# Second experts: results stored in tile order and gathered by token in two parts, in place of results scattered to their tokens

### Which function is being tuned?

```python
scores = softmax(flat @ router_w.T + router_bias)
topk_scores, topk_idx = top_k(scores, 4)
topk_scores = topk_scores / topk_scores.sum(-1)
h = silu(einsum('nd,ehd->neh', flat, gate_w)) * einsum('nd,ehd->neh', flat, up_w)
expert_out = einsum('neh,edh->ned', h, down_w)
sel = take_along_axis(expert_out, topk_idx[:, :, None], axis=1)
out = (sel * topk_scores[:, :, None]).sum(axis=1)
out = out + silu(flat @ sgate_w.T) * (flat @ sup_w.T) @ sdown_w.T
x = layernorm(x + out)
```

### What does the change do?

Results are stored in tile order with plain DMAs, one for each group. The two batches of a part have tiles of their own: 96 tiles for each part, with the padding of 32 experts in each, so 192 tiles in 48 groups. For each token and choice the row of its result is computed (`dense_rows`, VectorE), and GpSimd fetches the rows by 128 indirect gathers of 128 rows, 64 for each part when its groups are stored, four in flight. VectorE multiplies by the gate and adds in one operation. The rows that are scattered lose the two extra columns, and with them the second copy of x. All eight halves of the shared branch run behind the groups, and the last stage is merged into this one. The order of a group on TensorE changes too: the second transpose comes one group late, the down product two.

```diff
-    for n in range(GROUPS):
-        if n == HELD:
-            for k in range(K1):
-                scatter_rows(k)
-        pool.wait_ge(y_done, n + 1)
-        for t in range(FT):
-            spaced.start(out=G.expert_out1, out_offset=bass.IndirectOffsetOnAxis(
-                ap=place_to[:, n * FT + t:n * FT + t + 1], axis=0), in_=y[n % Y_RING][:, t, :], ...)
+    for i in range(HALVES):
+        if i % BATCH == 0:
+            wait_kept(pool, (i // BATCH + 1) * PART_GROUPS)
+        if i % 2 == 0:
+            pool.wait_ge(S.dense_done, i // 2 + 1)
+        if i >= GOT_RING:
+            pool.wait_ge(got_read, 2 * (i - GOT_RING + 1))
+        for t in range(HALF_TILES):
+            for k in range(K1):
+                at = i * HALF_TILES + t
+                gathers.start(out=got[i % GOT_RING][:, t, k, :], out_offset=None, in_=G.expert_out1[i // BATCH],
+                              in_offset=bass.IndirectOffsetOnAxis(ap=G.dense1[:, at, k:k + 1], axis=0), ...)
+        for power in POWERS_BEHIND.get(i, ()):
...
+def store(n):                                                       # ScalarE's queue
+    act.wait_ge(y_done, n + 1)
+    part, m = divmod(n, PART_GROUPS)
+    act.dma_start(G.expert_out1[part][m * FT * P:(m + 1) * FT * P, :].rearrange("(t p) c -> p t c", p=P),
+                  y[n % RING][:]).then_inc(kept[n % RING], 16)
...
+def dense_rows(dve, S, order, b):
+    G, wide = S.G, [P, TB * K1, E1]
...
+    order.mark(dve.tensor_tensor(S.is_expert, G.iota_eb[:, None, :].to_broadcast(wide),
+                                 chosen[:, :, None].to_broadcast(wide), ALU.is_equal))
...
+    order.mark(dve.tensor_tensor(S.moved, S.is_expert, S.delta[:, b // 2, None, :].to_broadcast(wide), ALU.mult))
...
+    order.mark(dve.tensor_reduce(S.move[:], S.moved, AX.X, ALU.add))
...
+def emit_sums(i, q):                                                # VectorE
+    wait_landed(dve, got_landed, (i * HALF_TILES + 2 * q + 2) * K1)
+    for k in range(K1):
+        for t in (2 * q, 2 * q + 1):
+            at = i * HALF_TILES + t
+            last = dve.scalar_tensor_tensor(out=acc[:, at, :], in0=got[i % GOT_RING][:, t, k, :],
+                                            scalar=G.gate1[:, at, k:k + 1],
+                                            in1=acc[:, at, :] if k else G.x_rows[:, at, :], op0=ALU.mult, op1=ALU.add)
...
 for n in range(GROUPS):                                              # TensorE
...
-    emit_gu(n)
-    emit_piece(n, "a")
+    emit_group(n)
     if n:
-        emit_y(n - 1)
+        emit_hT(n - 1)
     if n + 1 < GROUPS:
         emit_xT(n + 1)
-    emit_piece(n, "b")
-    emit_hT(n)
-    emit_piece(n, "c")
+    if n >= 2:
+        emit_y(n - 2)
...
+for i in range(HALVES):
+    for c in range(HC1):
+        emit_chunk(i, c)
+        if c == 0 and i == 0:
+            emit_y(GROUPS - 1)
+        elif c == 0:
+            emit_out(i - 1)
+emit_out(HALVES - 1)
...
+SUMS_BESIDE_GROUPS = {34: (0, 0), 36: (0, 1), 39: (1, 0), 41: (1, 1), 44: (2, 0), 46: (2, 1)}
+SUMS_BESIDE_CHUNKS = {(0, 1): (3, 0), (0, 3): (3, 1), (3, 1): (4, 0), (3, 3): (4, 1),
+                      (5, 1): (5, 0), (5, 3): (5, 1), (7, 1): (6, 0), (7, 3): (6, 1)}
```

More of the change, by code:

```diff
@@ L1409, in scatter_args, with wait_rows, emit_clear_ends @@
     return dict(out=G.sorted1, out_offset=bass.IndirectOffsetOnAxis(ap=G.to_row1[:, b * TB + t, k:k + 1], axis=0),
[L1410 to L1420, removed]
+                in_=S.x(b)[:, t, :], in_offset=None, bounds_check=ROWS1 - 1)
+def wait_rows(pool, S, b, k):
+    if k == 0:
         pool.wait_ge(S.scaled[1], (b + 1) * TB)
[L1422 to L1425, removed]
+    if k == 0 and b == BATCH // 2:
+        pool.wait_ge(S.ends_cleared, E1 * 16)
     pool.wait_ge(S.rows_ready, b * K1 + k + 1)
-    pool.tensor_copy(source[:, :, PLACE_AT], G.place_of1[:, k, tiles(b)]).then_inc(S.placed, 1)
-    pool.tensor_copy(source[:, :, GATE_AT], G.gate1[:, tiles(b), k]).then_inc(S.placed, 1)
-    pool.wait_ge(S.placed, 2 * (b * K1 + k + 1))
+def emit_clear_ends(nc, sp, G, S, part, first, last):
+    for e in range(first, last, 8):
+        _, at = nc.values_load_multi_w_load_instructions(
+            S.end_row[0:1, part, e:min(e + 8, last)], engines=(mybir.EngineType.SP,), min_val=0, max_val=E1 * REGION - P,
+            skip_runtime_bounds_check_because="a region holds one row for each token and two tiles more")
+        for row in at:
+            sp.dma_start(G.sorted1[bass.ds(row, P), :], G.blank[:]).then_inc(S.ends_cleared, 16)
 def emit_scatter1(pool, S, b, k, t):
-    pool.indirect_dma_start(oob_is_err=False, **scatter_args(S, b, k, t)).then_inc(S.scattered[k % 2], 16)
+    pool.indirect_dma_start(oob_is_err=False, **scatter_args(S, b, k, t)).then_inc(S.scattered[b // 2], 16)
 def measure(dve, S, order, x, b, y):
@@ L1522, in choose @@
     order.ready()
-    order.mark(dve.tensor_copy(S.top_at_f[:], S.top_at[:, :, 0:K1]))
+    order.mark(dve.tensor_copy(S.G.chosen1[:, tiles(b), :], S.top_at[:, :, 0:K1]))
     yield
@@ L1588, in pick, with part_tiles @@
         order.ready()
-        order.mark(dve.tensor_reduce(S.row[:], S.picked[:], AX.X, ALU.add))
+        order.mark(dve.tensor_reduce(G.row1[:, tiles(b), k], S.picked[:], AX.X, ALU.add))
         yield
         order.ready()
-        dve.tensor_copy(G.to_row1[:, tiles(b), k], S.row[:]).then_inc(S.rows_ready, 1)
+        dve.tensor_copy(G.to_row1[:, tiles(b), k], G.row1[:, tiles(b), k]).then_inc(S.rows_ready, 1)
         yield
         dve.wait_ge(S.rows_ready, b * K1 + k + 1)
[L1597 to L1608, removed]
+PART_TILES = 2 * SEQ * K1 // P + E1
+def part_tiles(dve, S, order, part):
+    tiles_now = S.tiles[:, part, 0:E1]
+    first = S.start0 if part == 0 else S.start_b
+    order.mark(dve.tensor_tensor(S.tiles_f[:], S.start[:], first[:], ALU.subtract))
     yield
     order.ready()
-    order.mark(dve.tensor_scalar(S.tiles_i[:], S.tiles_f[:], float(P - 1 if last else 0), None, ALU.add))
+    order.mark(dve.tensor_scalar(S.tiles_i[:], S.tiles_f[:], float(P - 1), None, ALU.add))
+    dve.tensor_copy(S.end_row[:, part, :], S.start[0:1, :]).then_inc(S.ends_done, 1)
     yield
@@ L1616, in tile_table @@
     order.ready()
-    order.mark(dve.tensor_copy(S.tiles_f[:], S.tiles_i[:]))
+    order.mark(dve.tensor_copy(tiles_now, S.tiles_i[:]))
     yield
     order.ready()
-    order.mark(dve.tensor_tensor(S.tiles_f[:], S.tiles_f[:], taken[:, 0:E1], ALU.subtract))
-    order.mark(dve.tensor_tensor(S.skipped[:], taken[:, 1:E1 + 1], taken[:, 0:E1], ALU.subtract))
-    order.mark(dve.tensor_tensor(S.first_row[:], S.G.iota_p[:, 0:1], taken[:, 0:1], ALU.add))
+    if part == 0:
+        order.mark(dve.scalar_tensor_tensor(out=S.start_b[:], in0=tiles_now, scalar=float(P), in1=S.start0[:],
+                                            op0=ALU.mult, op1=ALU.add))
+        yield
+        order.ready()
+        dve.wait_ge(S.ends_done, 1)
+        order.mark(dve.tensor_copy(S.start[:], S.start_b[:]))
+        yield
+        order.ready()
+def tile_table(dve, S, order, part):
+    tiles_now, earlier = S.tiles[:, part, 0:E1], S.tiles[:, 0, :]
+    table, delta = S.table[:, part, :], S.delta[:, part, :]
+    first = S.start0 if part == 0 else S.start_b
+    order.mark(dve.tensor_scalar(S.skipped[:], tiles_now, -1.0, float(REGION // P), ALU.mult, ALU.add))
+    order.mark(dve.tensor_tensor_scan(S.ends[:], S.G.ones[:, 0:E1], tiles_now, 0.0, ALU.mult, ALU.add))
     yield
     order.ready()
[L1625 to L1629, removed]
+    if part:
+        order.mark(dve.tensor_tensor(S.skipped[:], S.skipped[:], earlier[:, 1:E1 + 1], ALU.add))
+        yield
+        order.ready()
+        order.mark(dve.tensor_tensor(S.skipped[:], S.skipped[:], earlier[:, 0:E1], ALU.subtract))
+        yield
+        order.ready()
     order.mark(dve.tensor_scalar(S.compared[:], S.ends[:], S.G.iota_p[:, 0:1], None, ALU.is_le, ALU.add,
                                  accum_out=table[:, 0:1]))
+    order.mark(dve.tensor_tensor(S.tiles_f[:], S.ends[:], tiles_now, ALU.subtract))
     yield
@@ L1637, in tile_table @@
     order.mark(dve.tensor_reduce(table[:, 1:2], S.compared[:], AX.X, ALU.add))
-    if not last:
-        order.mark(dve.tensor_scalar(S.taken_ends[:, 1:E1 + 1], S.ends[:], float(PHASE_TILES[which]), None, ALU.min))
+    order.mark(dve.tensor_tensor(delta, S.tiles_f[:], first[:], ALU.subtract))
     yield
     order.ready()
-    order.mark(dve.tensor_tensor(table[:, 1:2], table[:, 1:2], S.first_row[:], ALU.add))
-    if not last:
-        order.mark(dve.tensor_tensor(taken[:, 0:E1], taken[:, 0:E1], S.taken_ends[:, 1:E1 + 1], ALU.add))
+    order.mark(dve.tensor_tensor(table[:, 1:2], table[:, 1:2], S.G.iota_p[:, 0:1], ALU.add))
     yield
     order.ready()
-    if not last:
-        order.mark(dve.tensor_tensor(taken[:, 0:E1], taken[:, 0:E1], S.taken_ends[:, 0:E1], ALU.subtract))
+    if part:
+        order.mark(dve.tensor_tensor(table[:, 1:2], table[:, 1:2], earlier[:, 0:1], ALU.add))
```

(183 more changed lines are left out.)

451 lines of the change are left out of this document (140 added, 311 removed).

### What did one profiled run look like?

One profiled execution on the slowest core, in us unless ns is written; L12 is line 12 of the kernel. 1 busy time (PEld: TensorE's weight loads), 2 busy tenths in 40 slices (PEclk: granted clock), 3 DMA queues, 4 the chain that ended last, 5 costly groups with the idle time before them and its releaser, 6 DMA issues. The chain is left out here.

```text
span 1427.6 us, 20365 instructions
## 1 busy us (share of the span) xinstructions
PE 1084.4 (76%) x6899; PEld 629.4 (44%) x6899; DVE 794.2 (56%) x2116; ACT 520.4 (36%) x816; POOL 508.4 (36%) x542
## 2 busy tenths in 40 slices
PE   5762148932799999989899989988689778766636
PEld 3652125721244344544344444433566656555313
DVE  4666730032867777777878786784273333323206
ACT  1430012413056456645565644645422212111103
POOL 3110044236315301531045302424455655556623
PEclk8985558975589999979999998998899979999858
DMA  3117003322213111321213232331443132221035
GB/s 103 59 60 144 1 26 86 118 48 68 79 43 91 47 36 44 83 55 36 58 39 100 53 89 76 86 111 61 135 115 103 42 99 71 75 74 36 29 113 181
DMA packets 90466, 106.23 MB, mean 74 GB/s; under 512 B 16931, under 2 KB 69932, under 8 KB 87334
## 3 DMA queue, kind: packets, MB, share of 16 engines
q1 hardware_dynamic: 76934, 78.49, 19.7%
q0 software_dynamic: 13072, 25.90, 6.5%
q10 hardware_dynamic: 360, 0.59, 0.1%
HBM read 63.29 MB, written 37.95 MB: 71 GB/s over the span
## 5 line engine op out<-in xcount | busy, mean ns | idle before, releaser
L2092 DVE TENSOR_REDUCE maxima<-psum 128x1 f32<-128x512 f32 (+4 forms) x624 | 391.1, 644 | 130.9 <-PE psum L1913 70.1
L2031 ACT ACTIVATE probs<-psum 128x1024 f32<-128x1024 f32 (+3 forms) x384 | 300.8, 809 | 299.1 <-PE psum L1928 225.3
L116 POOL DMA_INDIRECT expert_out<-g_y,g_place x160 | 155.2, 970 | 113.0 <-issue 71.5
L1908 PE MATMUL psum<-ka,qa 75*128 75x512 bf16 (+3 forms) x528 | 168.0, 351 | 25.5 <-DVE maxima L2092 14.3
L1941 PE MATMUL psum<-probs,v_wide 128*32 128x512 f32 (+3 forms) x1536 | 173.8, 526 | 0.0
L1924 PE MATMUL psum<-qa,ka 78*128 78x512 bf16 (+3 forms) x528 | 148.5, 345 | 3.8 <-ACT probs L2031 2.4
L1366 POOL DMA_INDIRECT w_gu<-expert_out,to_row x64 | 65.3, 1020 | 163.7 <-ACT probs L2031 103.2
L1928 PE MATMUL psum<-mask_k,ident_b 128*128 128x128 bf16 x512 | 107.0, 228 | 0.0
L1908 PEld LDWEIGHTS psum<-ka,qa 75*128 75x128 bf16 x528 | 47.2, 99 | 130.6 <-DVE maxima L2092 99.3
L2528 DVE TENSOR_TENSOR g_y<-psum,g_gate 128x512 f32<-128x512 f32 x40 | 27.5, 687 | 125.5 <-DMA expert_out<-g_y,g_place 118.5
L1913 PE MATMUL psum<-mask_q,ident_b 128*128 128x128 bf16 x512 | 96.0, 235 | 0.0
(11 more groups left out here) (339 smaller groups left out, 1793.4 us busy)
## 6 DMA issues: line engine op xcount, KB each, us to landing
g_rows<-sorted SPq DMA_DIRECT2D x160, 65.0 KB
qa<-q_steps SPq DMA_DIRECT2D x30, 192.0 KB
ka<-k_steps SPq DMA_DIRECT2D x10, 576.0 KB
w<-in_W SPq DMA_DIRECT2D x16, 256.0 KB
w_gu<-in_gu SPq DMA_DIRECT2D x4, 1024.0 KB
w_gu<-expert_out SPq DMA_DIRECT2D x8, 512.0 KB, 6.7
q_steps<-w_gu SPq DMA_DIRECT2D x12, 256.0 KB
k_steps<-w_gu SPq DMA_DIRECT2D x12, 256.0 KB
```

The source lines that it names most:

```text
L116: self.pool.indirect_dma_start(oob_is_err=False, **transfer).then_inc(self.landed[u], 16)
L1908: mm = pe.matmul(bank[:, h * width:(h + 1) * width], qa[b][0:ROWS_MAX, h0 + h, qt * P:(qt + 1) * P], ka[b][0:ROWS_MAX, h0 + h, seg * HALF: ...
L2031: act.activation(probs[k % PRING][:, 2 * pair:2 * pair + 2, 0:w], PS[:, 2 * pair:2 * pair + 2, 0:w], ACT.Exp).then_inc(exps, 1)
L2092: dve.tensor_reduce(maxima[:, seg, h0:h0 + heads, qt], bank[:, 0:heads * width].rearrange("p (h k) -> p h k", h=heads), AX.X, ALU.max).the ...
```

### How long did it take before?

| what | number |
|---|---|
| median of 3 plain runs | 1413.29 us |
| the profiled execution: its time, its span | 1429.92 us, 1427.6 us |
| TensorE busy | 1084.4 us (76%), 6899 instructions |
| VectorE busy | 794.2 us (56%) |
| ScalarE busy | 520.4 us (36%) |
| GpSimd busy | 508.4 us (36%) |
| multiplication by the gates (L2528, VectorE, 40 times): busy, idle before it | 27.5 us, 125.5 us, of which 118.5 us until an indirect store had landed |

### What happened to the run time?

The edit cost 3.5% of the run time.

The kernel became slower: 1463.71 us median (1454.3 to 1474.19, 10 runs) against 1416.62 us before (10 runs), ratio 1.0352, 95% interval 1.0301 to 1.0402. The profiled execution has a span of 1464.4 us.

What follows compares the result with a forecast made beforehand. Groups near TensorE's pace, then the shared branch, were to bound the stretch: 1016 + 250 + 107 + 12 = 1385 us against a span of 1427.6 us, 43 us less; from 1413.29 us, 1370 us, between 1338 and 1403.

Steps and rivals of the forecast that it cites:

- the overlap: Second experts and shared branch: both parts' gathers were to run beside other work, adding nothing to the span.
- fall beside the groups: The first part's gathers run while the groups of four tiles run; no time was added for them.
- fit: GpSimd's 64 gathers of the second part, 91 us, run beside the shared branch's eight halves, 107 us.
- The price of a gather: GpSimd's time for one indirect gather, taken from the earlier indirect stores: 0.970 us plus idle time, 1.42 us.
- Taking the indirect stores out of the groups: Second experts: groups, before one every 7.5 us, should run near TensorE's 4.6 us; 5.2 us was put on one.
- the 250 us that I gave them: Second experts: 48 groups, instead of 40 because of padding, at 5.2 us each.
- 1016 us: Start of the first group of the second experts, taken from the profile before; the forecast span counts from it.
- 107 + 12 = 119 us: Behind the groups: eight shared-branch halves at 13.3 us, 107 us, then 12 us for the last half's sum, moments, norm and store.
- The way to the other side: Slower case, chance 0.08: engine waits keep groups at 6.5 us, gathers take 2 us; span 1468 us, about 1453 us measured.

### Why was the prediction wrong?

It was forecast that the change brings 1413 to 1370 us; it took 1463.7 us.

**The main cause.** While GpSimd issues indirect gathers back to back, one each 1.30 us, TensorE gets hardly anything done: it is busy 1.29 of 20 us in the middle of such a run. With the 128 gathers made plain loads of the same size (of consecutive rows, not of the tokens' rows), issued by the same engine at the same places, the kernel took 1344.8 us (one run); issued by SyncE 1346.3 us (four runs). With the gathers left as they are but bounded so that they move next to nothing it took 1466.0 us (one run). So indirect gathers in this place cost about 1463.7 - 1344.8 = 119 us, by being issued as indirect ones and not by their bytes. Between the profiled executions of the changed kernel and of the one with plain loads, 121.3 us in all, it can be told where: the groups' starts span 296.6 us against 221.7 us (75 us), and from the last group's start to the end it takes 161.1 us against 117.5 us (44 us); the first group starts 2.8 us later.

**The step that failed.** It is the overlap: the prediction let the first part's gathers "fall beside the groups" and the second part's 64 "fit" beside the shared branch (91 us of GpSimd within 107 us), at no cost to TensorE. It counted GpSimd's time for a gather and compared it with TensorE's, as if neither touched the other. That cost, put at nothing without a reason, is the 119 us. The price of a gather was put at 1.42 us, from the stores, and is 1.30 us (1.00 us busy, 0.30 us between); that wasn't the fault. The stores before had stood with two in flight, one each 1.6 us (median), and TensorE ran beside them; the prediction named no reason why gathers with four allowed in flight, 1.30 us apart, should leave it alone too.

**What was right.** Taking the indirect stores out of the groups frees them. Where no gathers are issued a group takes 4.0 us, and with plain loads the 48 groups start within 221.7 us, less than the 250 us that I gave them; the first starts at 1003.9 us, where 1016 us was taken. Behind the last group 107 + 12 = 119 us were forecast for the shared branch and the final sums; with plain loads 117.5 us pass from its start. So with plain loads the kernel was faster than the forecast 1370 us, by 25 us. That gathers without the hold-up would give the same isn't shown, since a plain load also holds GpSimd for less (0.54 us against 1.00 us).

**The way to the other side.** I gave groups of 6.5 us and gathers of 2 us, a span of 1468 us, and a chance of 0.08. The span was 1464.4 us and the groups 6.3 us apart, but by luck and not for that reason: the groups aren't slow one by one, they stand for some 60 us in one stretch and some 17 us in another, and the gathers aren't slow at all.

**What the trace of before would have told.** The first experts, which the change doesn't touch, gather their rows in the same way, four allowed in flight: 25 gathers, one each 1.30 us, from 194.8 us on. The profile before shows TensorE there:

```profile
213.19 4.04 PE L933 MATMUL psum<-w,hT 128*128 128x128 f32 x34
218.50 0.40 PE L933 MATMUL psum<-w,hT 128*128 128x128 f32 x2 [1.27 <-issue]
219.91 0.27 PE L933 MATMUL psum<-w,hT 128*128 128x128 f32 x1 [1.01 <-issue]
220.62 0.37 PE L933 MATMUL psum<-w,hT 128*128 128x128 f32 x1 [0.44 <-issue]
221.30 0.37 PE L933 MATMUL psum<-w,hT 128*128 128x128 f32 x1 [0.32 <-issue]
222.73 0.56 PE L933 MATMUL psum<-w,hT 128*128 128x128 f32 x1 [1.06 <-issue]
```

34 matmul records go by in 4.0 us, and then one or two at a time, while the gathers follow at 1.30 us. The prediction used rows of the changed stretch only.

**A pause is no full cure.** With two gathers in flight the kernel took 1401.7 us, 0.9875 of the kernel before; with a pause behind every eight 1392.4 us, the groups still 37 us longer than with plain loads; with a blanked tile behind each gather, one each 2.3 us, 1463.0 us, though TensorE did a group in 4.0 us beside the first part's gathers until VectorE's sums had to wait for them. The second part's 64 gathers come behind the first part's, so whatever slows either is paid at the end: with two in flight the first part's last gather starts at 1280.1 us, 33 us behind the start of the last group, and the second part's start between 1281.6 and 1396.3 us, 1.82 us each, the last of them behind the shared branch.

The Trainium skill, page "DMA: Bandwidth & Descriptors", section "Issuing engines are not separate DMA queues", says that transfers of all issuing engines run on the same DMA engines and interleave there. That would have spoken for bytes as the cause. No run here tests the interleaving itself; what the runs show is that these bytes did not hold TensorE up: beside the same bytes from SyncE, at 175 GB/s in all, it did five groups in 20 us, and the kernel took 1346.3 us.

What in an indirect gather holds TensorE up stays open, and so does whether the pauses alone help or also the smaller number in flight. The waits show when TensorE's results could be used, not when its matmuls ended; that the matmuls themselves are late, and not only the signal of their end, is suggested by the first experts above, where TensorE takes them up one at a time. It was not tried whether indirect stores at the same pace do it too.

### What carries over to other kernels?

Before an engine's stream of indirect gathers is put "beside" TensorE's work, look in the trace for a place where such a stream already runs, and see what TensorE does there; a sum of busy times doesn't show it. If gathers must run beside matmuls, break the stream (two in flight instead of four gave 1401.7 us here, a wait behind every eight 1392.4 us), and count what the slower stream costs at the end, where nothing hides it. Judge such a variant by the stretch and not by the total: with a pause behind each gather TensorE ran undisturbed in a kernel that was no faster (1463.0 us).

### What did the runs show of the hardware that I had not expected?

- Indirect gathers of 128 rows of 512 bytes, 1.30 us from one to the next, hold up TensorE; an instruction that needed its matmuls went on up to 46.9 us after their modelled end. In the Trainium skill, page "SBUF — State Buffer", section "SBUF: two separate sides", stands of the engines' ports to SBUF: "PE, ACT, and DVE's dedicated pair never wait on anyone". The trace shows TensorE standing; whether it is for SBUF is not shown, so it does not contradict the page.
- The hold-up doesn't need the rows: gathers bounded to row 0 take as long (999 ns mean), with 0 GB/s moved in a window in which TensorE is busy 2.07 of 20 us.
- A plain load of the same 64 KB costs GpSimd 0.54 us against 1.00 us, and 24 of them in 20 us leave TensorE at 18.78 us busy of 20.
- With 2.3 us from one gather to the next TensorE is undisturbed (18.20 of 20 us busy beside nine of them), and with two in flight, ten gathers in 20 us, it is too (18.78 of 20 us).
